# Order of TensorE's work in the softmax loops: context products ahead of the probability transposes

### Which function is being tuned?

```python
# x4, DK = 64
q = (nx @ attn_q[i]).reshape(b, s, H, DK)
k = (nx @ attn_k[i]).reshape(b, s, H, DK)
v = (nx @ attn_v[i]).reshape(b, s, H, DK)
scores = jnp.einsum('bqhd,bkhd->bhqk', q, k) + bias
attn = jax.nn.softmax(scores, axis=-1)
ctx = jnp.einsum('bhqk,bkhd->bqhd', attn, v).reshape(b, s, H * DK)
h = h + ctx @ attn_o[i]
...
# x2, Dh = 16
scores = jnp.einsum('bhqd,bhkd->bhqk', q, k) / jnp.sqrt(jnp.float32(Dh))
attn = jax.nn.softmax(scores, axis=-1)
out = jnp.einsum('bhqk,bhkd->bhqd', attn, v)
```

### Which lines change?

In the loop on TensorE the block that issues the context products moves from behind the two transposes to ahead of them. No instruction is added or removed, no ring changes its size, and nothing changes on the other engines.

```diff
@@ -1050,12 +1050,12 @@
                     m.then_inc(self.sem["down_ready"], 1)
             if i == 4:
                 self.pe.wait_ge(self.sem["v_copied"], self.at("v_copied"))
+            j = i - 5
+            if j >= 0 and j % group == group - 1:
+                self.context_group(j, dh, bias, v)
             for j in (i - 4, i - 3):
                 if 0 <= j < n:
                     self.turn_probs(j, bias)
-            j = i - 5
-            if j >= 0 and j % group == group - 1:
-                self.context_group(j, dh, bias, v)
```

### What did one profiled run look like?

One profiled execution on the slowest core, in us unless ns is written; L12 is line 12 of the kernel. 1 busy time (PEld: TensorE's weight loads), 2 busy tenths in 40 slices (PEclk: granted clock), 3 DMA queues, 4 the chain that ended last, 5 costly groups with the idle time before them and its releaser, 6 DMA issues.

```text
span 1193.9 us, 17927 instructions
## 1 busy us (share of the span) xinstructions
PE 1107.0 (93%) x6706; PEld 915.3 (77%) x6706; DVE 536.6 (45%) x1746; ACT 437.4 (37%) x1098; POOL 460.6 (39%) x497
## 2 busy tenths in 40 slices
PE   6998999899899999999989999999868999898898
PEld 6676786677776899987778688999546888666788
DVE  6335547665456220034644632002875444565431
ACT  1142427466266322216715723221412211165321
POOL 6211516464454333425545533430414225054420
PEclk8598998999999999999999999999989999969989
DMA  6003320020200212422020021222101024101110
GB/s 258 27 1 132 117 67 28 1 100 1 93 2 1 93 47 93 169 96 73 2 93 1 2 77 63 93 97 86 58 1 40 1 80 141 55 1 46 49 47 14
DMA packets 20592, 72.98 MB, mean 61 GB/s; under 512 B 2414, under 2 KB 8174, under 8 KB 20250
## 3 DMA queue, kind: packets, MB, share of 16 engines
q1 hardware_dynamic: 19352, 67.42, 15.9%
q10 hardware_dynamic: 578, 4.20, 0.9%
q0 software_dynamic: 576, 0.22, 0.1%
HBM read 71.41 MB, written 0.42 MB: 60 GB/s over the span
## 4 chain that ended last, share of the span: by engine, by line
PE 76%; DVE 13%; ACT 4%; issue 4%; POOL 4%; DMA 1%; DVEq 0%; POOLq 0%; ACTq 0%
PE bank L715 67%; PE bank L1016 6%; DVE stats L1585 1%; DVE xs L1655 1%; POOL parts L2020 1%; POOL prob L1979 1%; ACT prob L1414 1%; ACT xs L1346 1%; DVE h L1727 1%; POOL rstd L2031 1%; DVE probT L1924 1%; PE bank L833 1%; DVE mv L1588 1%; DVE ve L1592 1%; ACT probT L1268 1%
## 5 line engine op out<-in xcount | busy, mean ns | idle before, releaser
L715 PE MATMUL bank<-xs,parts 128*128 128x512 f32 (+1 forms) x1800 | 375.2, 361 | 32.9 <-DVE xs L1655 8.1
L715 PEld LDWEIGHTS bank<-xs,parts 128*128 128x128 f32 x1800 | 295.8, 190 | 96.4 <-issue 19.0
L715 PE MATMUL bank<-wts,hid 128*128 128x192 f32 (+1 forms) x1584 | 267.6, 329 | 1.2 <-ACT hid L1384 0.8
L715 PEld LDWEIGHTS bank<-wts,hid 128*128 128x128 f32 x1584 | 261.6, 192 | 6.3 <-issue 2.0
L2018 POOL TENSOR_SCALAR parts<-raw 128x1536 fp32r<-128x1536 f32 (+5 forms) x60 | 78.9, 1315 | 322.5 <-PE bank L715 137.5
L2020 POOL TENSOR_TENSOR parts<-raw,parts 128x1536 fp32r<-128x1536 f32 (+5 forms) x60 | 181.2, 3020 | 5.0
L2041 POOL TENSOR_SCALAR prob<-prob,rden 128x256 f32<-128x256 f32 x288 | 132.4, 479 | 88.5 <-DVE rden L1706 88.5
L1393 ACT ACTIVATE hid<-bank 128x512 f32<-128x512 f32 x120 | 70.5, 599 | 174.9 <-PE bank L715 174.8
L2031 POOL TENSOR_TENSOR rstd<-ve,neghalfs 128x2 f32<-128x2 f32 x40 | 28.1, 703 | 241.4 <-DVE ve L1594 126.5
L1745 DVE SCALAR_TENSOR_TENSOR x<-bank,cw,x 128x192 f32<-128x192 f32 x64 | 23.8, 413 | 179.9 <-PE bank L715 179.8
L715 PE MATMUL bank<-hid 64*128 64x256 f32 (+2 forms) x592 | 89.3, 423 | 3.6 <-ACT prob L1414 3.0
(11 more groups left out here) (250 smaller groups left out, 1287.3 us busy)
## 6 DMA issues: line engine op xcount, KB each, us to landing
raw<-in_T1m_up SPq DMA_DIRECT2D x8, 768.0 KB, 5.4
raw<-in_T3m_up SPq DMA_DIRECT2D x8, 768.0 KB, 5.3
wts<-in_T1m_down SPq DMA_DIRECT2D x8, 576.0 KB, 3.8
wts<-in_T3m_down SPq DMA_DIRECT2D x8, 576.0 KB, 3.7
bias<-bias_rows SPq DMA_DIRECT2D x2, 1536.0 KB, 9.7
raw<-in_T_q SPq DMA_DIRECT2D x4, 768.0 KB, 5.6
raw<-in_T_k SPq DMA_DIRECT2D x4, 768.0 KB, 5.0
raw<-in_T_v SPq DMA_DIRECT2D x4, 768.0 KB, 4.3
```

Of the source, the lines that this page charges most:

```text
L715: return self.pe.matmul(out, lhsT, rhs, start=first, stop=last)
```

### How fast was the old version?

| what | before |
|---|---|
| median of 3 runs | 1198.46 us |
| the profiled execution's own time | 1195.79 us |
| its span | 1193.9 us |
| TensorE matmul busy | 1107.0 us (93%) |
| VectorE busy | 536.6 us (45%) |
| GpSimd busy | 460.6 us (39%) |
| ScalarE busy | 437.4 us (37%) |
| TensorE's share of the chain that ended last | 76% |
| mean granted TensorE clock | 0.957 |

### What did the forecast say?

TensorE was taken to bound the loops, with the change closing a cycle through ScalarE. Terms of 20, 3 and 5 us summed to 28, less 2 for ring reserve, giving 1225 us, range 1210 to 1238.

### What happened to the run time?

The edit cost 1.8% of the run time.

The changed kernel takes 1217.72 us (median of four runs, 1214.45 to 1220.09), the one before 1198.86 us in the same comparison (1196.62 to 1201.14). The ratio is 1.0184, 95% interval 1.0136 to 1.0232: slower by 18.9 us.

A forecast was written before the change was run, and what follows sets the result against it.

The forecast's parts named there:

- The steps with 64 features: Four TensorE loops: a ring through ScalarE's exponentials and copies lengthens steps from 3.11 to a mean 3.6 us, 20 us.
- steps with reserve in the rings: Steps in which the buffer rings still have slack: 2 us taken off the summed loss of 28 us.
- The loops with 16 features: Two loops: the transposes' 0.31 us wait moves to context products, some 0.3 us each two steps, 3 us.
- The ends of the loops: Ends of all six loops: last copies lose the context products beside them, about 0.8 us each, 5 us.
- No gain from the weight loads of the transposes: Strongest opposite case: context products ahead fill part of 28.5 us idle; 1191 us if exponentials were no brake.
- The sum: Whole kernel: terms of 20, 3 and 5 us give 28 us slower, less 2, so 1225 us.

### Why the kernel became slower, and where the prediction was right

The change put the context products ahead of the transposes in each step of the softmax loops, and the kernel went from 1198.86 to 1217.72 us (ratio 1.0184, 1.0136 to 1.0232). 1225 us had been predicted, in a range of 1210 to 1238.

**The main cause is a cycle through ScalarE.** The transposes moved back by the 1.02 us of the context products. Exponentials of tile i reuse the probability buffer of tile i-4 and so wait for its transposes. They had mostly been ready to run once the row maxima were there; now the transposes come last (the exponentials' waits for transposes went from 12.6 us, 8 of them, to 51.4 us, 49 of them). ScalarE's copies of the transposed tiles stand behind these exponentials in its order, and the next context products need the copies. One turn is context products 1.02, first transposed tile 0.75, exponentials 1.00 and copy with hand-over 0.62: 3.39 us with one copy on ScalarE and 3.91 with two, where a step had taken 3.11 us. Context products waited 24.4 us for ScalarE's copies. The page "TensorE: Matmul & The Clock Gate" of the Trainium skill, section "Architectural detail: the array is 16× 32×32, not 1× 128×128", says that ScalarE and VectorE take their queues strictly in order. The trace agrees: the copy starts at 277.69, directly behind the exponentials that ran from 276.69 on, although the transposed tile that it copies is the one whose end released these exponentials.

Two runs show that it is this cycle, by opening it in different places. With a fifth probability buffer (and one transposed tile less) the changed order took 1194.27 us, ratio to the kernel before 0.9999 (0.9976 to 1.0023). With the buffers as they were and the copies ahead of the exponentials it took 1193.68 us, ratio 1.0000 (0.9977 to 1.0023). In both, a step was back at 3.10 us. Neither edit helped the old order: 0.9982 (0.9948 to 1.0016) and 1.0000 (0.9973 to 1.0026). In both runs of the changed order the context products follow on the transposes with only scores between, as in the changed kernel, so that closeness alone does not cost the time.

Point by point:

- *The steps with 64 features: cycles of 3.85 and 3.35 us, 20 us in four loops, less 2 us for steps with reserve in the rings.* Right. Measured were 3.91 and 3.39 us, and without their ends the four loops lost 4 x 4.69 = 18.8 us.
- *The loops with 16 features: the wait for ScalarE's copy moves from the transposes to the context products, the cycle grows by 0.3 us every two steps, 3 us in all.* Right in its direction, wrong in the way and five times too large: the wait did not move, it split in two. Two steps went from 5.53 us (200.75 to 206.28) to 5.67 (200.89 to 206.56), and the two loops lost 0.35 and 0.22 us. Before, one delay of 0.38 us for ScalarE's copy stood in the two steps (scores to transposes 1.44 instead of 1.06 us). After, there are two, of 0.31 us ahead of transposes and 0.22 us ahead of context products.
- *The ends of the loops: 0.8 us in six loops, 5 us.* Two errors that nearly cancel. In the loops with 64 features it was 1.06 us each, 4.2 us in all, since the context products of tiles 20 and 21 no longer stand beside the last copies. With the old order put back at the ends alone a loop lost 1.13 us less. In the loops with 16 features it was nothing: context products of four tiles come only behind the last transposes in either order, and both wait 0.83 us there.
- *No gain from the weight loads of the transposes, idle 28.5 us with GpSimd named.* Right. They were idle 31.5 us after the change. Idle time of weight loads beside a TensorE with no gap is none that could be won.
- *The sum.* Predicted were 26 us. The six loops lost 23.6 us in the traces, and two errors stand against each other in it: the loops with 16 features lost 4 us less than predicted (0.6 instead of 4.6 us with their ends), those with 64 features 1.6 us more (23.0 instead of 21.4). The medians differ by 18.9 us, 4.7 us less than the loops of the traces; single runs scatter by 4.5 us before and 5.6 after, and the traced execution after was the slowest of its four. The four runs of the kernel before were also long ones: the 25 and 13 later runs of it have medians of 1195.74 and 1196.82 us, beside which the changed kernel is 22.0 and 20.9 us slower.

What stays open: with the fifth buffer each of the four loops was still 1.39 us longer than before, 5.6 us in all, and the measured ratio shows none of it (the interval ends at 2.8 us). Part of the answer is TensorE's clock: runs with the fifth buffer had mean granted clocks of 0.957 to 0.964, the 25 of the kernel before 0.950 to 0.963. At a clock of 0.957 they took 1197.4 to 1197.8 us beside 1195.7 to 1197.1 us before, at 0.960 1195.1 and 1195.6 beside 1190.5 to 1194.4. So at one clock some 2 us of the loss show; where the rest went, no run shows.

### What carries over to other kernels?

Before you move work on the engine that sets the pace, write down for each thing that it releases which other wait it competes with, and follow the ring of buffers round: moving transposes back by 1.02 us was harmless for the copies and not for the exponentials, which need the buffer that the transposes read. In a step that goes through an in-order engine twice, what releases TensorE (the copies, 1.05 us) belongs ahead of what has time (the exponentials). And look at the end of the loop by itself: work that covers a latency in each step covers it there too, and it was worth 1.06 us a loop.

### What was not expected of the hardware?

**A piece costs 0.15 us beside its instructions.** With the eight transposes of a step cut in two by the context products, nothing waited by the trace, and a step still went from 3.11 to 3.25 us. Four transposes took 0.59 us to the next piece and eight took 1.03, so four more cost 0.44 us (0.11 each) and the rest, 0.15 us, comes once a piece. What stands ahead matters: behind output products eight transposes took 0.96 us (292.44 to 293.40 in the kernel before). What of the switch costs it was not tried. The page "TensorE: Matmul & The Clock Gate" of the Trainium skill, section "LDWEIGHTS (loading the stationary operand)", gives the time of a weight load by its columns, 128 / 1.2 for 128 of them, an estimate of 107 ns. The 0.11 us from one transpose to the next agrees with it; a single load has 150 ns in the profile.

**The clock in a short loop moves more than the changes do.** The second loop with 16 features has the same instructions in all kernels. In the kernel before, by the windows of the trace (window us, busy time and instructions of each engine, granted clock, DMA share, GB/s), its first 20 us were at a granted clock of 0.50 to 0.55, the level of 1.2 GHz:

```profile
1054.00:1064.00 10.00, 9.79 (x43) 6.79 (x44) 5.46 (x14) 6.68 (x27) 6.00 (x13) 0.55 0.01 2
1064.00:1074.00 10.00, 10.00 (x52) 6.42 (x51) 4.97 (x14) 4.84 (x18) 3.69 (x9) 0.50 0.00 1
1074.00:1084.00 10.00, 9.69 (x87) 6.35 (x87) 7.34 (x18) 7.65 (x29) 5.81 (x13) 0.93 0.01 2
```

With the changed order and a fifth buffer the whole loop had 2.4 GHz:

```profile
1061.00:1095.00 34.00, 31.47 (x284) 21.65 (x284) 24.53 (x62) 26.75 (x100) 22.37 (x49) 1.00 0.01 2
```

In the 5 us ahead of the loop TensorE was busy 3.48 us at full clock in both executions (1049.16 to 1054.16 and 1056.06 to 1061.06), so its busy time ahead of the loop does not tell them apart; what does, no run shows. From the first scores to the end of the last context products this loop took 42.58 us in the kernel before, 33.92 us there, and 47.43 us with the context products between the transposes. TensorE was busy 9.79 and 10.00 of 10 us in the windows at half clock. A difference of a few microseconds between single executions of these kernels says nothing unless the loops themselves are compared at one clock.
